# Four attention and expert layers on one core: expert 0's weights split early, gathers two blocks ahead, two score banks

**Profiler page.** How to read it: one execution, slowest core, us unless ns; L and a number is a source line. 1 busy time by engine, 2 the same in 40 slices (tenths; PEclk the granted TensorE clock), 3 DMA queues, 4 the chain that set the end, 5 groups by cost and what they waited for, 6 DMA issues and landing times. The chain is left out here.

```text
span 3305.2 us, 52490 instructions
## 1 busy us (share of the span) xinstructions
PE 2697.6 (82%) x17564; PEld 2305.6 (70%) x17564; DVE 2339.6 (71%) x4945; ACT 1864.3 (56%) x3899; POOL 1287.4 (39%) x1160
## 2 busy tenths in 40 slices
PE   7738994799999984799669999999437876999946
PEld 4438994577777763799648888888416864888823
DVE  4425664788888874466558888888585556999978
ACT  1106772577777750577337777777034324898923
POOL 0037886422222224788642222222005535444500
PEclk9958997899999995899879999999658987999978
DMA  4017664000000001666410000000014434332110
GB/s 127 0 56 233 223 222 146 17 14 17 14 14 17 14 7 44 217 222 220 145 32 14 15 15 15 15 21 8 26 53 137 114 64 87 78 77 60 19 40 25
DMA packets 174150, 238.10 MB, mean 72 GB/s; under 512 B 27248, under 2 KB 135016, under 8 KB 173952
## 3 DMA queue, kind: packets, MB, share of 16 engines
q1 hardware_dynamic: 149152, 198.23, 20.5%
q0 software_dynamic: 12288, 25.31, 3.1%
q10 hardware_dynamic: 12512, 12.06, 1.1%
HBM read 172.68 MB, written 45.56 MB: 66 GB/s over the span
## 5 line engine op out<-in xcount | busy, mean ns | idle before, releaser
L2335 ACT ACTIVATE banks<-banks,bias 128x256 f32<-128x256 f32 (+1 forms) x432 | 192.2, 478 | 275.8 <-PE banks L2257 275.7
L2411 DVE CAST a_hi<-banks 128x512 fp32r<-128x512 f32 x248 | 171.0, 689 | 249.6 <-ACT banks L2335 248.8
L554 POOL TENSOR_SCALAR probs<-probs,inv 128x512 f32<-128x512 f32 x256 | 177.1, 692 | 421.5 <-DVE inv L749 421.5
L948 POOL TENSOR_SCALAR probs<-probs,inv 128x1088 f32<-128x1088 f32 x128 | 150.3, 1174 | 461.6 <-DVE inv L1242 461.6
L2257 PE MATMUL banks<-x_hi,w_hi 128*128 128x256 f32 (+1 forms) x864 | 267.8, 310 | 22.2 <-DVE x_lo L2380 21.5
L2271 PE MATMUL banks<-w_hi,a_lo 128*128 128x256 f32 x992 | 280.1, 282 | 0.0
L2271 PE MATMUL banks<-w_hi,a_hi 128*128 128x256 f32 x992 | 279.9, 282 | 0.0
L2271 PE MATMUL banks<-w_lo,a_hi 128*128 128x256 f32 x992 | 279.8, 282 | 0.0
L2257 PE MATMUL banks<-x_lo,w_hi 128*128 128x256 f32 (+1 forms) x864 | 262.2, 303 | 0.0
L2257 PE MATMUL banks<-x_hi,w_lo 128*128 128x256 f32 (+1 forms) x864 | 261.1, 302 | 0.0
L1426 POOL TENSOR_SCALAR probs<-probs,inv 128x512 f32<-128x512 f32 x256 | 177.3, 693 | 199.4 <-DVE inv L1650 199.4
(11 more groups left out here) (404 smaller groups left out, 8936.8 us busy)
## 6 DMA issues: line engine op xcount, KB each, us to landing
xT<-in_L_ffn_W SPq DMA_DIRECT2D x30, 1024.0 KB, 7.3
raw<-in_L_ffn_fc_w SPq DMA_DIRECT2D x24, 1024.0 KB, 6.2
raw<-in_L_ffn_W SPq DMA_DIRECT2D x24, 1024.0 KB, 6.1
xT<-in_L_ffn_fc_w SPq DMA_DIRECT2D x22, 1024.0 KB, 7.1
rows<-sorted_x SPq DMA_DIRECT2D x46, 256.0 KB, 2.7
sorted_y<-y ACTq DMA_DIRECT2D x46, 256.0 KB, 3.1
k_hi<-k_hi SPq DMA_DIRECT2D x64, 128.0 KB, 2.3
k_hi<-k_hi SPq DMA_DIRECT2D x32, 256.0 KB, 3.4
```

Of the source, the lines that this page charges most:

```text
L554: pool.tensor_scalar(probs[:, u % PROBS, :], probs[:, u % PROBS, :], inv[:, u % 8:u % 8 + 1], 1.0, ALU.mult, ALU.mult).then_inc(normed, 1)
L2335: op = act.activation(up_of, up_of, act_fn, bias=bias[:, u, f:f + 1])
L2411: dve.tensor_copy(a_hi[g % RING][:, :EACH * B], up_of).then_inc(hi_done, 1)
```

**Old kernel.**

| what | value |
|---|---|
| time, median of 3 runs | 3312.2 us (3310.61 to 3314.42) |
| time of the profiled execution | 3306.71 us |
| its span | 3305.2 us |
| TensorE matmul busy | 2697.6 us (82%) |
| VectorE busy | 2339.6 us (71%) |
| ScalarE busy | 1864.3 us (56%) |
| GpSimd busy | 1287.4 us (39%) |

**Reference program.**

```python
x = x + L0_xattn(norm(x), ctx)          # one head
x = x + L0_ffn(norm(x))                 # top 2 of 8 experts, gelu
x = x + L1_xattn(norm(x), ctx)          # 16 heads of 64
x = x + L1_ffn(norm(x))                 # top 2 of 8 experts, relu
x = x + L2_xattn(norm(x), ctx)
x = x + L2_ffn(norm(x))                 # expert choice, 512 tokens each
x = x + L3_xattn(norm(x), ctx)
x = x + L3_ffn(norm(x))

# L0_ffn, per expert e (H = 256, F = 1024)
logits = xf @ Wg; top_vals, top_idx = top_k(logits, 2)
comb = softmax(top_vals) spread over the experts * alpha
hdn = layernorm(xf, ln_w[e], ln_b[e])
a = gelu(hdn @ fc1_w[e] + fc1_b[e])
out += (a @ fc2_w[e] + fc2_b[e]) * comb[:, e:e + 1]

# L2_ffn: each expert takes its 512 best tokens
scores = softmax(xt @ Wr); G, idx = top_k(scores.T, 512)
h = gelu(xt[idx] @ W1 + b1); X_e = h @ W2 + b2
out = zeros.at[idx].add(G * X_e)

# L1_xattn, per head of 64
sim = (q @ k.T) * 64 ** -0.5; out = softmax(sim) @ v; out @ Wo + bo
```

**Change tried.** Four edits. A new object holds expert 0's raw and split weights for each expert stage; it loads them at the start of the norm, and ScalarE and GpSimd split them during routing; the expert stage starts with the counts of these splits already raised. In routing, the first step limit becomes -1, so that each expert has a block even without tokens, and block 0 is expert 0's. In the third expert stage the gathers of block n + 2 are issued after the scatters of block n - 1 (before: those of block n + 1 at the head of block n's work), and the wait for a scatter's landing moves ahead of the next scatter. The 16-head attention has 2 score banks and 4 ring banks (before: 3 and 3).

```diff
-    S_SETS, T_BANKS, O_BANKS = 3, [3, 4, 5], [6, 7]
+    S_SETS, T_BANKS, O_BANKS = 2, [2, 3, 4, 5], [6, 7]
...
+@dataclass
+class FirstExpert:
...
+    def load(self, sp):
+        sp.dma_start(self.raw1[:], self.w1[0].rearrange("(c p) f -> p c f", p=P)).then_inc(self.w1_loaded, 16)
+        sp.dma_start(self.raw2[:], self.w2[0].rearrange("(c p) d -> p c d", p=P)).then_inc(self.w2_loaded, 16)
+
+    def round(self, act, rounded):
+        act.wait_ge(self.w1_loaded, 16)
+        for c in range(DC):
+            act.activation(self.w1_hi[:, c, :], self.raw1[:, c, :], ACT.Copy).then_inc(rounded, 1)
+        act.wait_ge(self.w2_loaded, 16)
+        for part in range(2):
+            half = slice(part * FCH // 2, (part + 1) * FCH // 2)
+            act.activation(self.w2_hi[:, half, :], self.raw2[:, half, :], ACT.Copy).then_inc(rounded, 1)
+
+    def subtract(self, pool, rounded):
+        for c in range(DC):
+            pool.wait_ge(rounded, c + 1)
+            pool.tensor_tensor(self.w1_lo[:, c, :], self.raw1[:, c, :], self.w1_hi[:, c, :].bitcast(F32), ALU.subtract)
+        for part in range(2):
+            half = slice(part * FCH // 2, (part + 1) * FCH // 2)
+            pool.wait_ge(rounded, DC + part + 1)
+            pool.tensor_tensor(self.w2_lo[:, half, :], self.raw2[:, half, :], self.w2_hi[:, half, :].bitcast(F32),
+                               ALU.subtract)
...
 # route_top2
+            pool.memset(steps[:, 0:1], -1.0)
             pool.affine_select(out=earlier[:], in_=earlier[:], compare_op=ALU.is_gt, fill=0.0, base=0,
                                pattern=[[1, P]], channel_multiplier=-1).then_inc(filled, 1)
+            first_expert.subtract(pool, rounded)
...
         def _(act):
+            first_expert.round(act, rounded)
             act.wait_ge(gap_ready, 1)
             act.activation(e[:], gap[:], ACT.Exp).then_inc(exp_ready, 1)
...
 # route_expert_choice: subtract at the end of GpSimd's list, round at the end of ScalarE's
...
 # expert_blocks, GpSimd
             def scatter(n, u, t):
                 if t == 0:
+                    if n:
+                        landed(n - 1)
...
-                if t == tiles - 1:
-                    wait_apart(pool, y_out, 16 * tiles * (n + 1), y_added)
+            def landed(n):
+                wait_apart(pool, y_out, 16 * tiles * (n + 1), y_added)
...
             def beside(n, u, before, more):
-                if more and chosen is not None:
-                    gather(n + 1, 1 - u)
                 for c in range(DC if more else 0):
                     split_w1(n + 1, 1 - u, c)
...
                 if before and chosen is not None:
                     for t in range(tiles):
                         scatter(n - 1, 1 - u, t)
+                if chosen is not None and n + 2 < blocks:
+                    gather(n + 2, u)
 
             if chosen is not None:
                 gather(0, 0)
-            for c in range(DC):
-                split_w1(0, 0, c)
+                gather(1, 1)
...
 # expert_blocks, ScalarE
-            for c in range(DC):
-                round_w1(0, 0, c)
-            for part in range(2):
-                round_w2(0, 0, part)
+            act.sem_inc(w1_hi_done, DC)
+            act.sem_inc(w2_hi_done, 2)
+            act.wait_ge(w1_loaded[0], 32)
...
 # routed_ffn
-            with nc.sbuf_tensor(f"token_rows_{k.stage}", [P, TILES, D], F32) as rows:
-                layer_norm(nc, k, 1e-5, eps_again=eps_again, rows=rows, rows_too=True, add_norm=add_norm)
-                route_top2(nc, k, wg, alpha, tiles * P, places, weights, block_expert)
+            with ExitStack() as stack:
+                first = first_expert(stack, w1, w2)
+                with nc.sbuf_tensor(f"token_rows_{k.stage}", [P, TILES, D], F32) as rows:
+                    layer_norm(nc, k, 1e-5, eps_again=eps_again, rows=rows, rows_too=True, add_norm=add_norm,
+                               early=first.load)
+                    route_top2(nc, k, wg, alpha, tiles * P, places, weights, block_expert, first)
```

More of the change, by code:

```diff
@@ L10 @@
 from contextlib import ExitStack
+from dataclasses import dataclass
 import concourse.bass as bass
@@ L1667, in _, with route_top2 @@
                     split_v(v_chunk(i))
+@dataclass
+class FirstExpert:
+    w1: object
+    w2: object
+    raw1: object
+    raw2: object
+    w1_hi: object
+    w1_lo: object
+    w2_hi: object
+    w2_lo: object
+    w1_loaded: object
+    w2_loaded: object
+    def load(self, sp):
[18 more added lines that the diff above has]
+                               ALU.subtract)
 def sorted_blocks(block_rows):
     return (2 * TOKENS - EXPERTS) // block_rows + EXPERTS
-def route_top2(nc, k, wg, alpha, block_rows, places, weights, block_expert):
+def route_top2(nc, k, wg, alpha, block_rows, places, weights, block_expert, first_expert):
     with ExitStack() as ctx:
@@ L1693, in route_top2 @@
         earlier = sb("earlier", [P, P])
-        filled, marked, counted = sem("filled"), sem("marked"), sem("counted")
+        filled, marked, counted, rounded = sem("filled"), sem("marked"), sem("counted"), sem("first_rounded")
         loaded, chain, gap_ready, exp_ready, logits_ready = (
@@ L1713, in _ @@
             mm.then_inc(logits_ready, 1)
-            pe.wait_ge(filled, 2)
+            pe.wait_ge(filled, 3)
             pe.wait_ge(marked, 1)
@@ L1724, in _ @@
             pool.memset(earlier[:], 1.0).then_inc(filled, 1)
-            pool.iota(steps[:], pattern=[[block_rows, MOST]], base=0, channel_multiplier=0, allow_small_or_imprecise_dtypes=True)
+            pool.iota(steps[:], pattern=[[block_rows, MOST]], base=0, channel_multiplier=0, allow_small_or_imprecise_dtypes=True)\
+                .then_inc(filled, 1)
             pool.iota(numbers[:], pattern=[[1, BLOCKS]], base=0, channel_multiplier=0, allow_small_or_imprecise_dtypes=True)
-            pool.wait_ge(filled, 1)
+            pool.wait_ge(filled, 2)
+            pool.memset(steps[:, 0:1], -1.0)
             pool.affine_select(out=earlier[:], in_=earlier[:], compare_op=ALU.is_gt, fill=0.0, base=0,
                                pattern=[[1, P]], channel_multiplier=-1).then_inc(filled, 1)
+            first_expert.subtract(pool, rounded)
         @block.scalar
         def _(act):
+            first_expert.round(act, rounded)
             act.wait_ge(gap_ready, 1)
@@ L1767, in _ @@
                      for n in range(EXPERTS)])
-            dve.wait_ge(filled, 2)
+            dve.wait_ge(filled, 3)
             settle(dve.tensor_tensor(started[:], upto[:, TILES - 1, :].unsqueeze(2).to_broadcast([P, EXPERTS, MOST]),
@@ L1795, in _, with route_expert_choice @@
                    *[dve.tensor_reduce(weights[:, :, r], hot[r][:], AX.X, ALU.add) for r in range(2)])
-def route_expert_choice(nc, k, wr, capacity, order, slot_f, slot_half):
+def route_expert_choice(nc, k, wr, capacity, order, slot_f, slot_half, first_expert):
     DIGIT = 16
@@ L1826, in route_expert_choice @@
         reached, summed, marked, back = sem("reached"), sem("summed"), sem("marked"), sem("back")
+        rounded = sem("first_rounded")
         block = ctx.enter_context(nc.Block())
@@ L2064, in expert_blocks @@
 def expert_blocks(nc, k, blocks, tiles, cols_table, w1, w2, act_fn, affine,
-                  chosen=None, table=None, x_acc=None, rows_in=None, rows_out=None, block_expert=None, early=None):
+                  chosen=None, table=None, x_acc=None, rows_in=None, rows_out=None, block_expert=None, first=None):
     B = tiles * P
@@ L2090, in expert_blocks @@
         spare = k.xT[:].rearrange("p c n -> p (c n)")
-        raw1 = [(early[0] if early else sb("raw1", [P, DC, FF]))[:], spare[:, :DC * FF].rearrange("p (c f) -> p c f", c=DC)]
-        raw2 = [(early[1] if early else sb("raw2", [P, FCH, D]))[:], spare[:, DC * FF:].rearrange("p (c d) -> p c d", c=FCH)]
+        raw1 = [first.raw1[:], spare[:, :DC * FF].rearrange("p (c f) -> p c f", c=DC)]
+        raw2 = [first.raw2[:], spare[:, DC * FF:].rearrange("p (c d) -> p c d", c=FCH)]
         cols = sb("cols", [P, 2, CHUNKS])
[L2094 to L2097, removed]
+        w1_hi = [first.w1_hi, sb("w1_hi1", [P, DC, FF], F32R)]
+        w1_lo = [first.w1_lo, sb("w1_lo1", [P, DC, FF], F32R)]
+        w2_hi = [first.w2_hi, sb("w2_hi1", [P, FCH, D], F32R)]
+        w2_lo = [first.w2_lo, sb("w2_lo1", [P, FCH, D], F32R)]
         rows = sb("rows", [P, 2, tiles, WIDE])
@@ L2107, in expert_blocks @@
         w1_loaded, w2_loaded = ([sem(f"{n}_loaded{u}") for u in range(2)] for n in ("w1", "w2"))
-        if early:
-            w1_loaded[0], w2_loaded[0] = early[2:]
+        w1_loaded[0], w2_loaded[0] = first.w1_loaded, first.w2_loaded
         rows_loaded = [pool_sem(f"rows_loaded{u}") for u in range(2)]
@@ L2156, in load @@
                     e = sp.value_load(block_expert[0:1, bass.ds(n, 1)], min_val=0, max_val=EXPERTS - 1)
-                ahead = early and isinstance(n, int) and n == 0
```

(48 more changed lines are left out.)

**Effect.** New time over old: 0.9858, so faster.

The changed kernel takes 3268.15 us (median of 4 runs, 3260.29 to 3272.51) against 3313.31 us (4 runs): ratio 0.9858, 95% interval 0.9841 to 0.9874, so 45 us faster. The profiled execution took 3272.51 us, the slowest of the four, with a span of 3271.1 us; the difference of the two profiled spans is 34 us.

The account below looks back on a forecast made before the run. TensorE's instruction order was taken to set the pace, the gain being waits it no longer has: 14 (routed stages) + 18 (third stage) + 0 (16-head attention) = 32 us, giving 3280 us, range 3263 to 3296.

Parts of the forecast that it names:

- 18 in the third: Third expert stage: 19 us from vanished row waits and a higher clock, less 1 us for GpSimd subtracting in routing.
- Issued a block earlier, the gathers land in time.: Third expert stage: gathers issued a block earlier remove TensorE's 15.1 us of waits for gathered rows.
- 15.1 us of waits: Third expert stage: TensorE's 5 waits for gathered rows, up to 4.5 us each, were to go.
- 4 for the granted clock: Third expert stage: the granted clock after the row waits stays up, estimated at 4 us gained.
- where I had counted 1: Third stage's routing: 1 us lost because GpSimd subtracts beside VectorE's search.
- I count zero: 16-head attention: a fourth ring bank takes most of 12.5 + 6.8 us of waits, two score banks add waits; zero net.
- new waits for the exponential: 16-head attention: with two score banks, scores wait some 0.4 us beside q and k of each of 32 packets.
- Routed stages, 7 us each: First two expert stages: weights already split let matmuls start 8 us earlier in the first; 7 us counted in each, 14 in all.
- The 1 us that I took off for the second expert's weights: Routed stages: the second expert's weights arrive barely in time for block 0 and take back some 1 us.

**Why the prediction was right on the total and wrong on the third stage and the banks.**

The forecast was 3280 us (3263 to 3296), from 7 us in each routed stage, 18 in the third and nothing in the 16-head attention; 3268.15 us was measured, 45 us faster. In the traces the routed stages gave 13.1 us where 14 was forecast, the third stage 19.7 for 18 and the 16-head attention 6.6 for nothing.

**The main cause.** The largest part is the third expert stage, 396.57 to 376.90 us in the traces, and its cause is that GpSimd no longer waits for a scatter to land before it issues the next gather. With that wait alone put back the stage took 395.17 us and the kernel 3290.2; with the gather alone moved back to one block ahead they took 376.61 and 3264.35, as fast as the change. The wait cost that much because it let the queue's next 2 MB of expert weights out beside the gathers: with the wait kept but the weights held until the rows had landed, TensorE's waits for rows fell from 13.7 to 1.2 us, the stage took 376.48 us and the kernel 3264.04.

**"Issued a block earlier, the gathers land in time."** The waits went, as forecast, but this step named the wrong edit. I read the gather's new place in the text as a block earlier. It is not: on GpSimd's list the end of one block's work and the head of the next are neighbours, so the order from block 1 on is unchanged, and only the landing wait between them moved. That this term came out is luck: the forecast gave nothing to the landing wait, and the gains came only because the change moved it too. With the gathers issued two blocks ahead and the wait left behind the scatter, TensorE still waited 13.0 us for rows, and the kernel took 3290.2 us. The Trainium skill, page "DMA: Bandwidth & Descriptors", section "Issuing engines are not separate DMA queues", says that DMAs of all issuing engines run on the same 16 DMA engines and interleave. The traces agree: with loads issued by SyncE beside gathers issued by GpSimd, TensorE could go on only 6.65 us after the last gather, and with the loads held until the rows had landed, they went out 3.00 us after it.

**The size of the third stage.** I counted 15.1 us of waits and 4 for the granted clock. From the first matmul with weights to the next norm the stage gave 229.47 - 207.52 = 21.95 us, so 6.9 beyond the waits. They lie in the matmuls themselves: the same 1208 kept TensorE busy for 188.06 us where it had been 195.02, 7.0 less, with the mean granted clock at 0.95 where it had been 0.92, and 195.02 x 0.92 / 0.95 is 188.9. The profiled kernels without long waits for rows all had 187.9 to 189.3 us there at 0.95, the three with them 194.1 to 196.7 at 0.92 to 0.93. Behind one wait of 4.5 us in the kernel before, the granted clock stood at 0.50 for 2 us. So the clock's term had the right mechanism, and its 4 us should have been 7. Up to that first matmul, norm and routing took 2.3 us longer by the traces where I had counted 1; 2.1 of it are one VectorE instruction, told of at the end.

**"I count zero" for two score and four ring banks.** This term was mis-sized; the attention went from 685.18 to 678.59 us. I expected new waits for the exponential of some 0.4 us beside q and k of each of 32 packets, and waits came: 47 of 0.28 us on average, 13.3 us in all, while 21.4 us of waits for a ring bank went (12.5 and 6.8, and 2.1 at the turning of probabilities). The zero followed from no sum: at 0.4 us per packet the new waits would be 12.8 us, 6.5 less than 12.5 + 6.8, and at 0.4 for q and again for k 25.6, 6.3 more. Nor do the two kinds of waits add: with two score banks and still three ring banks the attention took 687.64 us, against 686.70 with three and three. The third score bank was worth under 1 us, within the spread of executions, the fourth ring bank 9.0.

**Routed stages, 7 us each.** Right in size: 6.8 and 6.4 us. The chain from the first transpose to the first matmul with weights went from 11.58 and 10.79 us to 3.62, 8.0 and 7.2 less, and the transposes began 1.1 and 1.2 us later after the norm's start, which is within what this start varied by between kernels with the same code there (2.3 and 2.0 us). The 1 us that I took off for the second expert's weights did not show: from the first matmul with weights to the next norm it was 278.88 us before and 279.01 after, and in the second of these stages 277.43 and 277.03. That the total of each came to nearly 7 is thus in part luck. Of loading and splitting only the loading was needed: with the weights loaded early but split at the start of the stage the chain was 3.62 and 3.61 us, and the kernel took 3258.99 us, as fast as the changed one within the intervals.

**What stays open.** The profiled spans differ by 34 us, while the medians differ by 45; the profiled execution after was the slowest of four, and the third attention, which the change does not touch, took from 699.6 to 704.9 us in the profiled kernels. So the traces account for 34 of the 45 us. How the waits for a score bank and for a ring bank hide in one another was not followed instruction by instruction.

**What to carry to other kernels.**

Write out an engine's instructions in order before and after, and compare them, before you believe that a line moved in a loop moves anything in time. When a small transfer is late, look at what large transfer went out beside it: a few microseconds of delay ahead of the small one can put it into the large one's company, and holding the large one back can cost nothing: here the third stage took 376.48 us with the weights held, and 376.61 with the gathers sent ahead of them. Work that overlaps the arrival of other data anyway need not be moved to an earlier phase; often its load alone is enough.

**What was not expected of the hardware.**

In the routing of the third stage, a VectorE instruction on 128 x 1 integers takes 2.29 us while GpSimd subtracts 128 x 1024 halves beside it, where it takes 0.16 us otherwise. Timeline of the changed kernel, VectorE, then GpSimd:

```profile
2347.50 0.69 DVE L1960 COPY scoresT<-banks 128x512 f32<-128x512 f32 x1 [0.16 <-PE banks L1903]
2348.22 2.29 DVE L1963 TENSOR_TENSOR cand<-prefix,jtab 128x1 int32<-128x1 int32 x1
...
2342.49 5.71 POOL L1701 TENSOR_TENSOR first_w1lo<-first_raw,first_w1hi 128x1024 fp32r<-128x1024 f32 x2 [17.21 <-ACT first_w1hi L1692]
2348.17 4.64 POOL L1705 TENSOR_TENSOR first_w2lo<-first_raw,first_w2hi 128x1024 fp32r<-128x1024 f32 x2
```

The 2.29 us are the length of one of the two GpSimd subtractions (4.64 / 2 = 2.32) that had started 0.05 us earlier. The copies from the banks just before, with one operand, kept their 0.69 us. With the subtractions taken out of routing the same instruction took:

```profile
2340.19 0.16 DVE L1951 TENSOR_TENSOR cand<-prefix,jtab 128x1 int32<-128x1 int32 x1
```

The page "SBUF — State Buffer" of the Trainium skill, section "SBUF: two separate sides", calls the port pair that the two engines share "an **exclusive lock**, not a bandwidth split": whichever starts first has it for its whole instruction, and a VectorE instruction with two SBUF inputs is one of those that need it, against a GpSimd instruction that reads SBUF. The traces agree, 2.29 us against 0.16, and they show the other order too. In the kernel with two score and three ring banks, which splits during routing as well, the VectorE instruction started 0.05 us ahead of the subtraction:

```profile
2354.72 0.16 DVE L1963 TENSOR_TENSOR cand<-prefix,jtab 128x1 int32<-128x1 int32 x1
2354.77 4.65 POOL L1705 TENSOR_TENSOR first_w2lo<-first_raw,first_w2hi 128x1024 fp32r<-128x1024 f32 x2
...
2358.64 0.80 DVE L1973 TENSOR_TENSOR prefix<-prefix,digit 128x1 int32<-128x1 int32 x1
```

It took its 0.16 us, and a later one of its kind, which takes 0.16 in the kernel before, ended 0.02 us after the second subtraction and took 0.80. So what splitting expert 0's weights during routing costs depends on which engine starts first: about 2.1 us, on the path, in the changed kernel, and 0.6 in that one, for work that fitted into the start of the expert stage for nothing.
